# Operands of the small variance and scale operations moved to PSUM in a two-layer convolution kernel

**Profiler page.** One profiled execution on the slowest core, in us unless ns is written; L12 is line 12 of the kernel. 1 busy time (PEld: TensorE's weight loads), 2 busy tenths in 40 slices (PEclk: granted clock), 3 DMA queues, 4 the chain that ended last, 5 costly groups with the idle time before them and its releaser, 6 DMA issues.

```text
span 4534.9 us, 131280 instructions
## 1 busy us (share of the span) xinstructions
PE 3567.6 (79%) x49888; PEld 3390.5 (75%) x49888; DVE 3727.3 (82%) x5077; ACT 2464.4 (54%) x4940; POOL 3131.3 (69%) x1207
## 2 busy tenths in 40 slices
PE   0000268998998989899999989899989999999986
PEld 0000168888888888888898888888888888898875
DVE  8999558888888888888888878888888888888883
ACT  0000246666666666666666656566666666666642
POOL 1000298887777878888887878777878787887840
PEclk9999999999999999999999999999999999999998
DMA  9999324776666767677767767666767677767756
GB/s 403 428 428 429 141 69 116 169 169 157 160 156 161 164 162 165 159 165 174 168 161 164 167 152 167 155 161 158 171 153 168 157 168 165 173 154 165 166 133 157
DMA packets 648698, 834.42 MB, mean 184 GB/s; under 512 B 94016, under 2 KB 586272, under 8 KB 623424
## 3 DMA queue, kind: packets, MB, share of 16 engines
q1 hardware_dynamic: 647776, 824.39, 69.5%
q10 hardware_dynamic: 224, 0.70, 0.0%
HBM read 433.69 MB, written 202.46 MB: 140 GB/s over the span
## 4 chain that ended last, share of the span: by engine, by line
PE 50%; DVE 15%; issue 8%; SPq 8%; DMA 4%; ACT 3%; DVEq 0%; POOL 0%; ACTq 0%
PE p L908 26%; PE p L951 18%; SPq L565 5%; PE pt L918 5%; DMA halo_top<-tile_lo 3%; DVE strip L765 2%; DVE columns L812 2%; DVE x1row L756 2%; DMA raw<-in_x_dram 1%; DVE bnp L793 1%; DVE columns L817 1%; DVE columns L810 1%; DVE strip L833 1%; DVE tile_lo L826 1%; ACT raw L625 1%
## 5 line engine op out<-in xcount | busy, mean ns | idle before, releaser
L717 POOL TENSOR_TENSOR band<-mask,wrow 128x1548 f32<-128x1548 f32 x768 | 2458.6, 3208 | 651.8 <-PE p L908 649.7
L908 PE MATMUL p<-x_hi,band 128*128 128x127 f16 (+1 forms) x13824 | 1297.2, 223 | 54.1 <-issue 27.8
L908 PE MATMUL p<-x_lo,band 128*128 128x127 f16 (+1 forms) x6912 | 1229.6, 223 | 0.0
L908 PEld LDWEIGHTS p<-x_hi,band 128*128 128x128 f16 x13824 | 1110.2, 100 | 61.2 <-issue 60.1
L951 PE MATMUL p<-taps_hi,tile_hi 128*128 128x192 f16 (+2 forms) x4224 | 1041.9, 251 | 110.0 <-DMA halo_top<-tile_lo 99.6
L625 ACT ACTIVATE raw<-raw,table 128x128 f32<-128x128 f32 x2304 | 917.3, 481 | 321.3 <-DMA raw<-in_x_dram 320.7
L951 PE MATMUL p<-taps_lo,tile_hi 128*128 128x192 f16 (+2 forms) x4224 | 1039.3, 250 | 0.0
L951 PE MATMUL p<-taps_hi,tile_lo 128*128 128x192 f16 (+2 forms) x4224 | 1001.9, 250 | 0.0
L826 DVE TENSOR_TENSOR tile_lo<-pt,tile_hi 128x512 f16<-128x512 f32 x768 | 514.1, 688 | 501.6 <-ACT tile_hi L653 500.3
L765 DVE STREAM_TRANSPOSE strip<-x1row 128x1024 f32<-128x1024 f32 x384 | 887.8, 2312 | 0.0
L653 ACT ACTIVATE tile_hi<-pt 128x512 f16<-128x512 f32 x768 | 443.7, 590 | 776.3 <-PE pt L918 776.0
(11 more groups left out here) (137 smaller groups left out, 4422.4 us busy)
## 6 DMA issues: line engine op xcount, KB each, us to landing
piece<-in_x_dram SPq DMA_DIRECT2D x96, 2048.0 KB, 21.8
out_dram<-strip SPq DMA_DIRECT2D x384, 512.0 KB, 6.2
raw<-in_x_dram SPq DMA_DIRECT2D x288, 512.0 KB, 6.0
x_full<-in_x_dram SPq DMA_DIRECT2D x96, 512.0 KB, 4.4
halo_bottom<-tile_hi SPq DMA_DIRECT2D x192, 160.0 KB, 2.8
halo_top<-tile_hi SPq DMA_DIRECT2D x192, 160.0 KB, 3.3
halo_bottom<-tile_hi SPq DMA_DIRECT2D x384, 80.0 KB, 3.4
halo_top<-tile_hi SPq DMA_DIRECT2D x384, 80.0 KB, 2.7
```

What stands on the lines that cost most here:

```text
L717: nc.gpsimd.tensor_tensor(band_words(q).rearrange("p (n a j) -> p n a j", n=n, j=K0), t["mask0"][:].rearrange("p (a j) -> p a j", j=K0).un ...
L908: ins = nc.tensor.matmul(p0[q % 2][:, b, first:last], band, x[:, image, first + dx - 1:last + dx - 1], start=n == 0, stop=n == len(work) - 1)
```

**Starting point.**

| what | value |
|---|---|
| median of 3 runs (lowest, highest) | 4542.69 us (4533.51, 4548.57) |
| profiled execution, its time and its span | 4536.69 us, 4534.9 us |
| busy share: TensorE matmul, VectorE, ScalarE, GpSimd | 79%, 82%, 54%, 69% |
| one step without scaling, 2446.50 to 2481.70 | 35.20 us; TensorE busy 35.20, VectorE 29.81, GpSimd 31.91; granted clock 1.00 |
| the step with scaling, 2481.70 to 2527.00 | 45.30 us; TensorE busy 38.06, VectorE 40.57, GpSimd 33.06; granted clock 0.92 |
| the next step without, 2527.00 to 2563.50 | 36.50 us; TensorE busy 35.40, VectorE 29.70, GpSimd 32.49; granted clock 1.00 |
| TensorE's transposes L918 waiting for `normalise` L643 | 164.3 us in 32 waits |
| TensorE's `conv1` L951 waiting for halo copies | 99.6 us in 60 waits |
| VectorE L826, `tile_lo` from PSUM and SBUF, 512 elements | 768 times, 688 ns on average |
| shortest of L810, L812, L817, L791, L793, L795 | 160, 159, 158, 259, 225, 224 ns |

**Reference program.**

```python
def _gn(v, G=32, eps=1e-5):
    g = v.reshape(B_, G, C_ // G, H_, W_)
    m = jnp.mean(g, axis=(2, 3, 4), keepdims=True)
    s = jnp.var(g, axis=(2, 3, 4), keepdims=True)
    return ((g - m) / jnp.sqrt(s + eps)).reshape(v.shape)

# layer 0: 3x3 depthwise, weights computed per sample; layer 1: 9x9 depthwise
x = x + _L0_conv_ref(_gn(x), ...)
x = x + _L1_conv_ref(_gn(x), L1_conv_diff_metric)
```

**Change tried.** The variance chain writes its intermediate values to `spread`, a part of the PSUM bank `pst`, and copies the centred means back to SBUF so that the square reads one operand from each; one operation is added. The scale chain keeps two intermediate values in PSUM (`spot`) and passes other operands as per-partition scalars; the product `s1` goes away, and the offset reads the mean from PSUM.

```diff
+    spot = {n: pst[:, 2 + i:3 + i] for i, n in enumerate(("s2", "s3"))}
+    spread = pst[:, 8:8 + 2 * GC * SUBS].rearrange("p (n s) -> p n s", s=2)
...
         def local_var(v):
...
-            dve.tensor_scalar(means, means, col["gm"][:, 0:1], None, ALU.subtract).then_inc(mean_chain, 1)
+            dve.tensor_scalar(spread, means, col["gm"][:, 0:1], None, ALU.subtract).then_inc(mean_chain, 1)
             need(dve, mean_chain, base + 2)
-            dve.tensor_tensor(means, means, means, ALU.mult).then_inc(mean_chain, 1)
+            dve.tensor_copy(means, spread).then_inc(mean_chain, 1)
             need(dve, mean_chain, base + 3)
-            dve.scalar_tensor_tensor(means, bnp[:, :, 2:6:3], 2.0 / BANK, means, ALU.mult, ALU.add).then_inc(var_sum, 1)
+            dve.tensor_tensor(spread, spread, means, ALU.mult).then_inc(mean_chain, 1)
+            need(dve, mean_chain, base + 4)
+            dve.scalar_tensor_tensor(spread, bnp[:, :, 2:6:3], 2.0 / BANK, spread, ALU.mult, ALU.add).then_inc(var_sum, 1)
             need(dve, var_sum, v.group + 1)
-            dve.tensor_reduce(col["vsum"][:], means, AX.XY, ALU.add).then_inc(var_local, 1)
+            dve.tensor_reduce(col["vsum"][:], spread, AX.XY, ALU.add).then_inc(var_local, 1)
...
         def scales(v, part):
...
-            dve.tensor_tensor(col["s1"][:], col["rs"][:], col["rs"][:], ALU.mult).then_inc(scale_chain, 1)
+            dve.tensor_scalar(spot["s2"], col["rs"][:], col["rs"][:, 0:1], col["vare"][:, 0:1], ALU.mult,
+                              ALU.mult).then_inc(scale_chain, 1)
             need(dve, scale_chain, base + 2)
-            dve.tensor_tensor(col["s2"][:], col["s1"][:], col["vare"][:], ALU.mult).then_inc(scale_chain, 1)
+            dve.tensor_scalar(spot["s3"], spot["s2"], -0.5 * SX, 1.5 * SX, ALU.mult, ALU.add).then_inc(scale_chain, 1)
             need(dve, scale_chain, base + 3)
-            dve.tensor_scalar(col["s3"][:], col["s2"][:], -0.5 * SX, 1.5 * SX, ALU.mult, ALU.add).then_inc(scale_chain, 1)
+            need(dve, norm_done, FILLS * GC * (v.group - 1))
+            dve.tensor_scalar(scale[v.gslot][:], spot["s3"], col["rs"][:, 0:1], None, ALU.mult).then_inc(scale_chain, 1)
             need(dve, scale_chain, base + 4)
-            need(dve, norm_done, FILLS * GC * (v.group - 1))
-            dve.tensor_tensor(scale[v.gslot][:], col["rs"][:], col["s3"][:], ALU.mult).then_inc(scale_chain, 1)
-            need(dve, scale_chain, base + 5)
-            dve.scalar_tensor_tensor(offset[v.gslot][:], col["gm"][:], -1.0, scale[v.gslot][:], ALU.mult,
+            dve.scalar_tensor_tensor(offset[v.gslot][:], pst[:, 0:1], -1.0, scale[v.gslot][:], ALU.mult,
                                      ALU.mult).then_inc(scales_ready, 1)
```

More of the change, by code:

```diff
@@ L405, in main_block @@
     bnp = sb("bnp", [H, GC * SUBS, 6])
[L406 to L410, removed]
+    columns = sb("columns", [H, 10])
+    col = {n: columns[:, i:i + 1] for i, n in enumerate(("msum", "vsum", "gm", "vare", "sd", "rs"))}
+    scale = [columns[:, 6 + i:7 + i] for i in range(2)]
+    offset = [columns[:, 8 + i:9 + i] for i in range(2)]
     def psum(name, shape):
@@ L784, in local_var @@
         def local_var(v):
-            base = 3 * v.group
+            base = 4 * v.group
             need(dve, mean_ready, v.group + 1)
@@ L790, in local_var @@
             means = bnp[:, :, 1:6:3]
-            dve.tensor_scalar(means, means, col["gm"][:, 0:1], None, ALU.subtract).then_inc(mean_chain, 1)
+            dve.tensor_scalar(spread, means, col["gm"][:, 0:1], None, ALU.subtract).then_inc(mean_chain, 1)
             need(dve, mean_chain, base + 2)
-            dve.tensor_tensor(means, means, means, ALU.mult).then_inc(mean_chain, 1)
+            dve.tensor_copy(means, spread).then_inc(mean_chain, 1)
             need(dve, mean_chain, base + 3)
-            dve.scalar_tensor_tensor(means, bnp[:, :, 2:6:3], 2.0 / BANK, means, ALU.mult, ALU.add).then_inc(var_sum, 1)
+            dve.tensor_tensor(spread, spread, means, ALU.mult).then_inc(mean_chain, 1)
+            need(dve, mean_chain, base + 4)
+            dve.scalar_tensor_tensor(spread, bnp[:, :, 2:6:3], 2.0 / BANK, spread, ALU.mult, ALU.add).then_inc(var_sum, 1)
             need(dve, var_sum, v.group + 1)
-            dve.tensor_reduce(col["vsum"][:], means, AX.XY, ALU.add).then_inc(var_local, 1)
+            dve.tensor_reduce(col["vsum"][:], spread, AX.XY, ALU.add).then_inc(var_local, 1)
         def scales(v, part):
-            base = 5 * v.group
+            base = 4 * v.group
             if part == 0:
```

**Predicted.** The prediction took TensorE to set the pace mid-kernel, except where VectorE is late once in each of 32 groups. Of 305 us less VectorE waiting it kept 8.5 us a group: 4543 - 270 = 4273 us, range 4220 to 4350.

**Effect.** Run time went down by 6.2%.

The kernel after takes 4262.85 us (4251.36 to 4270.28, 4 runs) against 4545.63 us (4533.51 to 4549.96, 4 runs): a ratio of 0.938, with a 95% interval of 0.9351 to 0.9408, or 283 us less. The profiled execution has a span of 4258.9 us.

What follows compares the result with a forecast made beforehand.

Steps and rivals of the forecast that it cites:

- the second SBUF operand: Six small VectorE operations: the waiting inside them comes from this; operations with one operand in PSUM do not show it.
- VectorE's relief: Six rewritten VectorE operations: 343.4 us less 38 us of shortest cases, 305 us less, 9.5 us a group.
- the new copy and the saved product cancelling: VectorE's chains: a copy comes in at about 0.2 us, a product goes out at 0.16 us; these cancel.
- How much of it lies on the path: Scaling step, 9.45 us over its neighbours' mean: nearly all on the path; 8.5 us a group taken, 270 us.
- some excess would stay in the dependent chain: Scaling step: some stays, as the chain still has nine dependent operations and two small matmuls; 8.5 us a group taken.
- Which wait it passes through: Scaling step: normalisation waits for the offset, TensorE for the normalisation (164.3 us), and the halo copies follow late.
- the halo copies: Scaling step: said to follow late after the normalisation; no size of their own given.
- The granted clock: TensorE in the scaling step: down to 0.92, named beside 7.24 us idle, with no term of its own.
- The slower alternative: Variance chain: GpSimd waits whatever the operands; one more operation waits up to 3.1 us a group, about 4590 us; slower 0.03.

**Why the prediction was right, and where a step was off.**

**The main cause.** In the kernel before, six small VectorE operations, run once in each group, waited inside the instruction for GpSimd's running instruction to end: five that read two tensors from SBUF, and the subtraction of the mean from 48 elements, from SBUF to SBUF. The change gives them forms with an operand or the result in PSUM, and these don't wait. VectorE's operations of the two chains went from 353.4 to 57.2 us, and the kernel from 4546 to 4263 us. This is shown from both sides. With the VectorE code left as it was and GpSimd's band product cut to a twelfth, the six old operations fell from 343.4 to 43.7 us, and the kernel took 4227 us; the changed kernel with the same cut took 4229 us. And with GpSimd as busy as ever, the changed operations take 157 to 287 ns on average, though GpSimd was running at the start of 17 to 31 of each 32. The Trainium skill, SBUF — State Buffer, § Who interferes with whom, says that a VectorE instruction with two SBUF inputs contends with a GpSimd instruction that reads SBUF, and that one with at most one SBUF input, outside a mode that uses two ports, does not; the trace agrees, with 123 long cases of the 124 in which GpSimd was running when one of the five old two-input operations began, and none of the 31 in which it was running when the reciprocal, with one input, began. The forecast put the wait on the second SBUF operand. That holds for five of the six lines, 304.7 of the 343.4 us; the subtraction, 38.7 us, reads a single tensor.

**VectorE's relief: right.** The forecast was 305 us of waiting less, with the new copy and the saved product cancelling. The measured relief is 296.2 us. It ended 9 us short of the forecast mainly because the new forms are a little slower than the shortest old ones: the first product of the scale chain takes 281 ns, where the shortest old product took 160.

**How much of it lies on the path: right in kind, a little small.** The forecast kept 8.5 us of a group's 9.5, 270 us. The step that holds the scale went from 46.72 to 37.34 us, 9.38 us less, and the kernel gained 283 us. The guess that some excess would stay in the dependent chain was the mis-sized term: at 37.34 us the scaling step is now between its two neighbours, 39.20 and 35.79 us.

**Which wait it passes through: only partly right.** The forecast had the time go through the offset: normalisation late, then the transposes, then the halo copies. TensorE's wait for the normalisation did go, from 164.3 to 0.9 us. The forecast left out a second wait of TensorE, 61.1 us for the reduction that ends the variance chain, which went too. Each wait belongs to one chain: with the scale chain alone changed, the wait for the normalisation fell to 2.1 us and the one for the reduction stayed at 49.2; with the variance chain alone changed, the one for the reduction was gone and the one for the normalisation stayed at 139.5. And the halo copies were the step that failed: TensorE's wait for them rose from 99.6 to 122.9 us, so none of the gain came from there.

Nor is a late offset needed for a loss. With six products that nobody reads placed behind the release of the offset in the changed kernel, VectorE was held (busy, with most of the time waiting inside these products) for 209.4 us more, and the kernel took 4443 us, 180 us more. ScalarE waited no longer for the offset than without them (124.0 and 129.1 us), but TensorE waited 129.9 us for the evictions of the first convolution, against 8.7. What counts is that VectorE is held: the 5 to 7 us that its other work leaves free in a step without scaling (29.8 us busy in 35.20 and 29.7 in 36.50) did not absorb this hold of 6.5 us a group, of which 5.6 us showed in the time. Which of its customers shows the wait depends on where the hold stands.

**The granted clock: a third of the gain showed there, unforecast as a term.** TensorE's busy time fell by 87.9 us for the same matmuls, as the mean granted clock rose from 0.959 to 0.985. With the six waiting products added to the changed kernel it fell to 0.964. In one scaling step before, the clock averaged 0.66 over 10 us in which TensorE was busy for 4.18; in one scaling step after it was 1.00 throughout the step. The forecast had it inside the 9.45 us by which the step exceeded its neighbours, so the sum holds; it named the clock, 0.92, beside the idle time, but gave it no term of its own.

**The slower alternative did not come.** It had the waits come whatever the operands are. None of the eight changed lines has one case of over 0.3 us. The price of that alternative, 4590 us, goes by about half of its own 3.1 us a group without saying why: the full 3.1 us in 32 groups would have made 4642 us.

**The parts.** With the variance chain alone changed the kernel took 4463 us, a gain of 69; with the scale chain alone 4341 us, a gain of 191. The sum, 260 us, is near the 283 of both. By the medians, 0.67 of the 102.6 us that the variance chain alone takes from VectorE comes back, 0.86 of the 221.1 us of the scale chain alone, and 0.95 of the 296.2 us of both. The intervals of the runs allow gains of 60 to 111 us for the variance chain and 167 to 223 us for the scale chain, so these rates can't be told apart.

**What to carry to other kernels.**

When a tiny operation on VectorE shows microseconds instead of its usual 0.2 us, compare its end with the end of the instruction on GpSimd: such a wait counts as busy time, and no list of waits names it. Forms with an operand or the result in PSUM took the wait away, at the price of one more copy of 0.2 us. In the products a per-partition scalar took the place of the second tensor as well, and what that does alone was not measured; the old subtraction had such a scalar, read and wrote SBUF, and waited. What such an edit is worth depends on how long GpSimd's instructions are (3.2 us here) and on how much of the hold lies on the path: here 0.86 to 0.95 of the larger holds did, and with short GpSimd instructions this one was worth nothing.

**What was not expected of the hardware.**

A single tensor is enough to wait. The subtraction from SBUF to SBUF on 48 float32 elements was long in 25 of the 28 cases in which GpSimd was running at its start, and when it alone was put back into the changed kernel, in 22 of 29. The one-element multiply-and-add from SBUF to SBUF (L814 before) was long in none of 17, the one-element reciprocal (L808) in none of 31, and the reduction of one SBUF tensor (L797) in none of 11. The Trainium skill, SBUF — State Buffer, § Who interferes with whom, says that copies, casts and `tensor_scalar` can enter a mode that uses both ports and then contend, and that `tensor_reduce` never does on this chip; these counts agree with both.

A wait can outlast the instruction that was running. With the variance chain alone changed, one product started at 2244.34 us and took 7.56 us. The timeline of GpSimd in that kernel has three instructions, back to back, in the way:

```profile
2243.45 2.13 POOL L710 TENSOR_TENSOR x_lo<-raw,x_hi 128x1024 f16<-128x1024 f32 x1
2245.54 6.33 POOL L719 TENSOR_TENSOR band<-mask,wrow 128x1548 f32<-128x1548 f32 x2
```

The product ended at 2251.90, with the last of them (2251.87). In that kernel this product outlasted the instruction that was running in 7 of its 32 cases. In the kernel before, one wait did so, the longest, at 9.84 us. So a two-input operation may be passed over more than once while GpSimd's instructions follow one another. GpSimd's instructions, on their side, got no longer from it: the band product took 3208 ns on average before and 3210 after.
